# Layer 0 of a three-layer interaction network: its last chunk in one matmul, and its input by way of a scratch in DRAM

### What is the reference?

```python
def _cin_layer(X0, Xi, W, b):              # X0: (batch, 39, 16)
    Wr = W.reshape(H, F0_, Fi)             # H = 128
    return jnp.einsum('hjk,bjd,bkd->bhd', Wr, X0, Xi) + b[None, :, None]

e = jnp.stack([tbl_0[ids[:, 0]], ..., tbl_38[ids[:, 38]]], axis=1)   # the X0 of 1024 samples
Xi = X0
for W, b in [(W0, b0), (W1, b1), (W2, b2)]:
    Xi = _cin_layer(X0, Xi, W, b)
    res.append(Xi.sum(axis=2))
z = jnp.concatenate(res, axis=1)           # then dense_ctx, and three dense layers
```

### Which lines change?

Layer 0's 780 pairs of fields still make 39 rows for each of 20 shifts, in seven chunks. The 39 rows of the shift by 18 are now spread over partitions that were unused (four chunks have 128 rows in place of 117; some rows of the shifts by 10 and 11 move too). The last chunk keeps the shift by 19 alone, three times over: its high part against the low weights, its high part again, against the high weights, and its low part, which VectorE writes over rows 64 to 102. One matmul takes all three. For this the weights are loaded in 14 pieces for each of the two arrays, in place of one.

x0 of a group is stored to a scratch in DRAM, five fields a store, with 20 fields repeated behind the 39. From there one load makes the three copies of x0, and one load makes three shifts of a chunk. The first block's chunks are still loaded from SBUF, in three to five pieces a chunk (18 on SyncE, 9 on ScalarE; 14 and 6 before).

```diff
-ROWS_AT = {(1 + i // 7, i % 7): range(5 * i, min(5 * i + 5, NF)) for i in range(8)}
+FIVES = [range(5 * i, min(5 * i + 5, NF)) for i in range(8)]
+STORES = [(f, 0) for f in FIVES] + [(f, NF) for f in FIVES[:4]]
+STORES_AT = {(1, i): STORES[2 * i:2 * i + 2] for i in range(6)}
+X0_AT = (2, 0)
...
+REST = CHUNKS0 - 1
+EXTRA = P - ROWS0
+EXTRA_AT = {1: 18, 2: 21, 4: 28, 5: 29}
+LOW_ROWS = slice(64, 64 + NF)
+def loads0(c):
+    if c == REST:
+        return [(i * NF, 19, NF) for i in range(3)]
+    pieces = []
+    for i in range(3):
+        s = 3 * c + i
+        if s == 10:
+            pieces += [(i * NF, s, 32), (i * NF + 32, 11, 7)]
+        elif s == 11:
+            pieces += [(i * NF, s, 28), (i * NF + 28, 10, 11)]
+        else:
+            pieces.append((i * NF, s, NF))
+    if c in EXTRA_AT:
+        pieces.append((ROWS0, EXTRA_AT[c], EXTRA))
+    return pieces
+def later_loads0(c):
+    if c == REST:
+        return ((0, 19, NF, 3, 0),)
+    if any(3 * c + i in (10, 11) for i in range(3)):
+        return [(r, s, n, 1, 0) for r, s, n in loads0(c)]
+    pieces = [(0, 3 * c, NF, 3, 1)]
+    if c in EXTRA_AT:
+        pieces.append((ROWS0, EXTRA_AT[c], EXTRA, 1, 0))
+    return pieces
...
+        x0_rows = nc.dram_tensor("x0_rows", (GROUPS, NF + SHIFTS, GCOLS), F32, kind="Internal").ap()
...
+            def copy_first_x0():
+                sp.wait_ge(s_x0, ROUNDS)
+                later = slice(COLS, GCOLS)
+                sp.dma_start(x0_rows[0, 0:NF, :], x0[0][0:NF, :]).then_inc(s_x0rows[0], 16)
+                sp.dma_start(x0_rows[0, NF:NF + SHIFTS, :], x0[0][0:SHIFTS, :]).then_inc(s_x0rows[0], 16)
+                for i, n in ((1, NF), (2, NF), (3, EXTRA)):
+                    sp.dma_start(x0[0][i * NF:i * NF + n, later], x0[0][0:n, later]).then_inc(s_x0full[0], 16)
+            def store_rows(g, fields, row):
                 sp.wait_ge(s_gathered[g % 2], 16 * NF * ((g + 1) // 2))
-                for f in fields:
-                    sp.dma_start(x0[g % 2][f:f + 1, :].rearrange("o (b d) -> o b d", d=D),
-                                 gathered[g % 2][:, f, :]).then_inc(s_x0rows[g % 2], 16)
+                sp.dma_start(x0_rows[g, row + fields.start:row + fields.stop, :].rearrange("f (b d) -> b f d", d=D),
+                             gathered[g % 2][:, fields.start:fields.stop, :]).then_inc(s_x0rows[g % 2], 16)
+            def load_x0(g):
+                sp.wait_ge(s_x0rows[g % 2], x0_rows_count(g))
...
+                sp.dma_start(x0[g % 2][0:ROWS0, :],
+                             rows_of_fields(g, 0, NF, everything, copies=3)).then_inc(s_x0full[g % 2], 16)
+                sp.dma_start(x0[g % 2][ROWS0:P, :],
+                             rows_of_fields(g, 0, EXTRA, everything)).then_inc(s_x0full[g % 2], 16)
...
             def load_shifted(k):
...
-                for i, s in enumerate(shifts0(c)):
-                    sp.dma_start(x0_shifted[i * NF:(i + 1) * NF, k % SLOTS, :],
-                                 x0[g % 2][s:s + NF, blk * COLS:(blk + 1) * COLS]).then_inc(s_shifted[k % SLOTS], 16)
...
+                if c == 0 and (blk == 0 or m == 1):
+                    sp.wait_ge(s_x0rows[g % 2], x0_rows_count(g))
+                sp.wait_ge(s_prods, k - SLOTS + 1)
+                for r, s, n, copies, step in later_loads0(c):
+                    sp.dma_start(x0_shifted[r:r + n * copies, k % SLOTS, :],
+                                 rows_of_fields(g, s, n, slice(blk * COLS, (blk + 1) * COLS), copies,
+                                                step)).then_inc(s_shifted[k % SLOTS], 16)
+            def load_w0(raw, name):
+                for c in (slice(0, 3), slice(4, REST)):
+                    sp.dma_start(raw[0:ROWS0, c, :], t[name][:, c, :]).then_inc(s_w0, 16)
+                for row, c, row0, c0, n in MOVED_WEIGHTS:
+                    sp.dma_start(raw[row:row + n, c, :], t[name][row0:row0 + n, c0, :]).then_inc(s_w0, 16)
...
-            sp.dma_start(w0_raw, t["w0"]).then_inc(s_w0, 16)
-            sp.dma_start(w0_mirror, t["w0_mirror"]).then_inc(s_w0, 16)
...
+            sp.wait_ge(s_w0zero, 2)
+            load_w0(w0_raw, "w0")
+            load_w0(w0_mirror, "w0_mirror")
             sp.dma_start(w1_raw[:, 0:NF, :], t["w1"]).then_inc(s_w1, 16)
...
-                r = rows0(c)
-                dve.tensor_tensor(prods_lo[k % 2][0:r, :], prods[k % 2][0:r, :], prods_hi[k % 2][0:r, :].bitcast(F32),
+                r = LOW_ROWS if c == REST else slice(0, rows0(c))
+                out = prods_hi if c == REST else prods_lo
+                dve.tensor_tensor(out[k % 2][r, :], prods[k % 2][r, :], prods_hi[k % 2][r, :].bitcast(F32),
                                   ALU.subtract).then_inc(s_low, 1)
...
+            dve.wait_ge(s_w0lo, 1)
+            dve.tensor_copy(w0_hi[0:NF, REST, :], w0_lo[0:NF, REST, :].bitcast(F32)).then_inc(s_w0rest, 1)
...
-                pe.matmul(ps_x1[:], w0_hi[0:r, c, :], prods_hi[k % 2][0:r, :], start=(c == 0), stop=False)
-                pe.matmul(ps_x1[:], w0_lo[0:r, c, :], prods_hi[k % 2][0:r, :], start=False, stop=False)
+                if c != REST:
+                    pe.matmul(ps_x1[:], w0_hi[0:r, c, :], prods_hi[k % 2][0:r, :], start=(c == 0), stop=False)
+                    pe.matmul(ps_x1[:], w0_lo[0:r, c, :], prods_hi[k % 2][0:r, :], start=False, stop=False)
                 pe.wait_ge(s_low, k + 1)
-                pe.matmul(ps_x1[:], w0_hi[0:r, c, :], prods_lo[k % 2][0:r, :], start=False,
-                          stop=(c == CHUNKS0 - 1)).then_inc(s_l0, 1)
+                pe.matmul(ps_x1[:], w0_hi[0:r, c, :], (prods_hi if c == REST else prods_lo)[k % 2][0:r, :],
+                          start=False, stop=(c == REST)).then_inc(s_l0, 1)
```

More of the change, by code:

```diff
@@ L68 @@
 Z2_AT = {5 + i: range(13 * i, 13 * i + 13) for i in range(3)}
-def shifts0(c):
-    return range(3 * c, min(3 * c + 3, SHIFTS))
-def rows0(c):
-    return NF * len(shifts0(c))
+REST = CHUNKS0 - 1
[26 more added lines that the diff above has]
+    return pieces
+def rows0(c):
+    return P if c in EXTRA_AT else ROWS0
+MOVED_WEIGHTS = (
+    (0, 3, 0, 3, 71), (71, 3, 32, REST, 7), (78, 3, 78, 3, 28), (106, 3, 2 * NF, REST, 1), (107, 3, 11, REST, 10),
+    (0, REST, NF, REST, NF), (NF, REST, NF, REST, NF), (2 * NF, REST, NF, REST, NF),
+    (ROWS0, 1, 0, REST, EXTRA), (ROWS0, 2, 21, REST, EXTRA),
+    (ROWS0, 4, 2 * NF + 28, 3, EXTRA), (ROWS0 + 3, 5, NF + 32, 3, 7),
+)
+W0_LOADS = 2 + len(MOVED_WEIGHTS)
 def terms_before(c, chunks):
@@ L97, in build @@
         w2 = sb("w2", [P, NF, H])
-        w0_hi = sb("w0_hi", [ROWS0, CHUNKS0, H], F32R)
-        w0_lo = sb("w0_lo", [ROWS0, CHUNKS0, H], F32R)
+        w0_hi = sb("w0_hi", [P, CHUNKS0, H], F32R)
+        w0_lo = sb("w0_lo", [P, CHUNKS0, H], F32R)
         ident = sb("ident", [P, P])
@@ L113, in build @@
         ids = sb("ids", [P, GROUPS, NF], I32)
+        x0_rows = nc.dram_tensor("x0_rows", (GROUPS, NF + SHIFTS, GCOLS), F32, kind="Internal").ap()
         gathered = [sb(f"gathered{i}", [P, NF, D]) for i in range(2)]
-        x0 = [sb(f"x0_{i}", [ROWS0, GCOLS]) for i in range(2)]
-        x0_shifted = sb("x0_shifted", [ROWS0, SLOTS, COLS])
+        x0 = [sb(f"x0_{i}", [P, GCOLS]) for i in range(2)]
+        x0_shifted = sb("x0_shifted", [P, SLOTS, COLS])
         x0_t = [sb(f"x0_t{i}", [P, TILES, NP2]) for i in range(2)]
@@ L121, in build @@
         x2 = sb("x2", [P, TILES, H])
-        prods = [sb(f"prods{i}", [ROWS0, COLS]) for i in range(2)]
-        prods_hi = [sb(f"prods_hi{i}", [ROWS0, COLS], F32R) for i in range(2)]
-        prods_lo = [sb(f"prods_lo{i}", [ROWS0, COLS], F32R) for i in range(2)]
+        prods = [sb(f"prods{i}", [P, COLS]) for i in range(2)]
+        prods_hi = [sb(f"prods_hi{i}", [P, COLS], F32R) for i in range(2)]
+        prods_lo = [sb(f"prods_lo{i}", [P, COLS], F32R) for i in range(2)]
         x1_hi = [sb(f"x1_hi{i}", [P, COLS], F32R) for i in range(2)]
@@ L129, in build @@
         terms = [[sb(f"terms{i}{q}", [P, TERMS + 2, H]) for q in range(2)] for i in range(2)]
-        w0_raw, w0_mirror = (x[0:ROWS0, 0:CHUNKS0, :] for x in terms[0])
-        rows = terms[1][0][0:BLOCK].rearrange("p u h -> p (u h)")[:, 0:ROWS0 * D].rearrange("p (r d) -> p r d", d=D)
+        w0_raw, w0_mirror = (x[:, 0:CHUNKS0, :] for x in terms[0])
+        rows = terms[1][0][0:BLOCK].rearrange("p u h -> p (u h)")[:, 0:P * D].rearrange("p (r d) -> p r d", d=D)
         pair_sums = sb("pair_sums", [P, NP2, GROUP])
@@ L159, in build @@
         s_w0lo = sem("w0_lo_ready")
+        s_w0rest = sem("w0_rest_ready")
+        s_w0zero = sem("w0_rows_zeroed")
         s_bsum = sem("bias_sums_ready")
@@ L168, in build @@
         s_x0rows = [sem(f"x0_rows{i}_stored") for i in range(2)]
-        s_x0full = [sem(f"x0_copies{i}_loaded") for i in range(2)]
+        s_x0full = [sem(f"x0_{i}_loaded") for i in range(2)]
         s_shifted = [sem(f"x0_shifted{i}_loaded") for i in range(SLOTS)]
@@ L224, in first_turned, with x0_count, rows_of_fields @@
```

(69 more changed lines are left out.)

### What does the profiler show before the change?

How to read it: one execution, slowest core, us unless ns; L and a number is a source line. 1 busy time by engine, 2 the same in 40 slices (tenths; PEclk the granted TensorE clock), 3 DMA queues, 4 the chain that set the end, 5 groups by cost and what they waited for, 6 DMA issues and landing times.

```text
span 1291.1 us, 24212 instructions
## 1 busy us (share of the span) xinstructions
PE 1242.8 (96%) x6963; PEld 1026.3 (79%) x6963; DVE 1006.2 (78%) x2968; ACT 946.5 (73%) x3076; POOL 939.5 (73%) x978
## 2 busy tenths in 40 slices
PE   2598999999999999999999999999999999999998
PEld 1477888888878888888887888888888888888877
DVE  2088999958997689967899588976899678885873
ACT  3076888858887688867888578875888678885873
POOL 7777899957998588966889578985889445552471
PEclk9689999999999999999999999999999999999999
DMA  6146666655665467636656556654666356654350
GB/s 241 33 104 129 122 139 140 128 100 104 148 131 118 84 137 153 137 75 122 143 119 128 108 106 143 135 117 84 140 148 136 74 117 146 129 127 104 70 108 2
DMA packets 107425, 152.73 MB, mean 118 GB/s; under 512 B 57640, under 2 KB 63024, under 8 KB 107036
## 3 DMA queue, kind: packets, MB, share of 16 engines
q0 software_dynamic: 28128, 85.16, 35.8%
q1 hardware_dynamic: 78852, 65.55, 19.1%
q10 hardware_dynamic: 312, 0.48, 0.1%
HBM read 10.22 MB, written 0.00 MB: 8 GB/s over the span
## 4 chain that ended last, share of the span: by engine, by line
PE 89%; POOL 6%; issue 2%; DVE 1%; DMA 1%; ACT 0%; DVEq 0%
PE part L828 22%; PE part L832 21%; PE part L829 21%; POOL gathered L364 6%; PE ps_top L871 5%; PE ps_x L806 4%; PE ps_x L803 4%; PE ps_x L804 4%; PE part L838 2%; PE ps_top L883 1%; PE ps_top L934 1%; PE ps_misc L789 1%; DVE terms L704 1%; DMA terms<-terms 1%; PE ps_top L884 0%
## 5 line engine op out<-in xcount | busy, mean ns | idle before, releaser
L532 ACT ACTIVATE terms<-part,x_t 128x128 f32<-128x128 f32 x2560 | 695.3, 385 | 243.6 <-PE part L832 235.7
L704 DVE SCALAR_TENSOR_TENSOR terms<-part,x_t,terms 128x128 f32<-128x128 f32 x2304 | 634.6, 341 | 169.8 <-PE part L832 166.5
L828 PE MATMUL part<-w_hi,x_hi 128*128 128x512 f32 (+1 forms) x1280 | 510.8, 399 | 5.1 <-ACT terms L532 2.9
L832 PE MATMUL part<-w_hi,x_lo 128*128 128x512 f32 (+1 forms) x1280 | 498.4, 389 | 0.0
L829 PE MATMUL part<-w_lo,x_hi 128*128 128x512 f32 (+1 forms) x1280 | 497.7, 389 | 0.0
L364 POOL DMA_INDIRECT gathered<-in_tbl,ids x312 | 362.6, 1162 | 74.7 <-issue 67.2
L828 PEld LDWEIGHTS part<-w_hi,x_hi 128*128 128x128 f32 x1280 | 241.2, 188 | 67.3 <-DVE terms L704 7.9
L832 PEld LDWEIGHTS part<-w_hi,x_lo 128*128 128x128 f32 x1280 | 241.1, 188 | 52.4 <-DVE x_lo L672 0.3
L829 PEld LDWEIGHTS part<-w_lo,x_hi 128*128 128x128 f32 x1280 | 242.2, 189 | 46.9
L385 POOL TENSOR_TENSOR terms<-terms 128x640 f32<-128x640 f32 x126 | 197.7, 1577 | 88.7 <-DVE prods L659 72.4
L667 DVE TENSOR_TENSOR prods_lo<-prods,prods_hi 117x512 fp32r<-117x512 f32 (+1 forms) x224 | 169.2, 755 | 2.5 <-ACT prods_hi L501 2.4
(11 more groups left out here) (86 smaller groups left out, 930.3 us busy)
## 6 DMA issues: line engine op xcount, KB each, us to landing
terms<-terms POOLq DMA_DIRECT2D x126, 640.0 KB, 6.0
x_shifted<-x SPq DMA_DIRECT2D x634, 78.0 KB
gathered<-in_tbl,ids POOLq DMA_INDIRECT x312, 2.3
x<-x SPq DMA_DIRECT2D x62, 78.0 KB
x<-gathered SPq DMA_DIRECT2D x273, 8.0 KB
pair_sums<-in_w SPq DMA_DIRECT2D x1, 2496.0 KB, 9.9
w<-in_w SPq DMA_DIRECT2D x1, 2496.0 KB
wt<-in_wt SPq DMA_DIRECT2D x1, 768.0 KB
```

What stands on the lines that cost most here:

```text
L532: ins = act.activation(terms[p][q][:, unit(i), :], part[:, k * H:(k + 1) * H], ACT.Copy, scale=x0_t[n % 2][:, 2 * p + q, j:j + 1])
L704: dve.scalar_tensor_tensor(out=total, in0=part_of(n, p, c, q)[:, k * H:(k + 1) * H], scalar=x0_t[n % 2][:, 2 * p + q, j:j + 1], in1=bias1[ ...
L828: pe.matmul(out, hi, w1_hi[:, f, :], start=True, stop=False)
L832: pe.matmul(out, lo, w1_hi[:, f, :], start=False, stop=True).then_inc(s_part, 1)
```

### How fast was the old version?

| | before |
|---|---|
| median of 3 runs | 1295.28 us (1294.45 to 1295.49) |
| the profiled execution's own time | 1292.95 us |
| its span | 1291.1 us |
| busy: TensorE matmul, weight load | 1242.8 us (96%), 1026.3 us (79%) |
| busy: VectorE, ScalarE, GpSimd | 1006.2 us (78%), 946.5 us (73%), 939.5 us (73%) |
| mean granted TensorE clock | 0.988 of full speed |

### Faster or slower?

New time over old: 1.0298, so slower.

| | before | after |
|---|---|---|
| median | 1294.87 us | 1332.21 us (1330.01 to 1335.03) |
| span of the profiled execution | 1291.1 us | 1333.2 us |
| matmuls | 6963 | 6899 |
| mean granted TensorE clock | 0.988 | 0.977 |

The ratio is 1.0298, with a 95% interval of 1.0285 to 1.0311. The forecast was 1285 us, in 1279.5 to 1290.5.

What follows compares the result with a forecast made beforehand. The prediction took TensorE to bound the kernel behind the start and summed 1295.3 - 14.3 (saved matmuls) + 4 (longer start) = 1285.0 us, with 1279.5 to 1290.5 us in 8 cases of 10.

Steps and rivals of the forecast that it cites:

- TensorE bounds the kernel, and a matmul is worth the distance of 0.23 us: Layer 0's last chunk, behind the start: two matmuls less in each of 31 blocks, 62 x 0.23 = 14.3 us less.
- The start costs about 4 us, all on the path: First block: more loads on SyncE (3.7 us) and ScalarE (3.1 us) before the first products, about 4 us more.
- this part stays hidden: Start: 28 loads of w0 push w1 back by some 12.5 us, hidden in ScalarE's idle time with 5 us to spare.
- In the steady part, SyncE issues far fewer loads: Steady part: SyncE issues far fewer loads; no time was entered in the sum for it.
- five slots lie ahead of the products: Steady part: the grown DRAM stores have most of a block to land, with five slots ahead; no time entered.
- The way to slower that was named: SyncE's queue held by small DRAM stores or the whole-group load, 28 us over seven groups, about 1313 us; slower: chance 0.08.

Runs made afterwards that it cites:

- the matmul part alone: The change with x0 and the shifts loaded from SBUF to SBUF, field by field, as in the kernel before: 1366.77 us, ratio 1.0554.

### Why was the prediction wrong?

The main cause: the change puts three shifts of x0 into one load from the scratch in DRAM, and such a load, described as three copies of 39 rows, runs on three of the 16 DMA engines. A chunk of shifts then takes 39 packets of 0.083 us on each, 3.2 us, and the products of a block come 3.3 us apart. So the loads hardly gain a lead on the products, the load of a whole group's x0, also on three engines, uses up what lead there is, and VectorE, and behind it TensorE, waits: 49.7 us for the shifts, in 17 places. With the same rows loaded 39 at a time, both for x0 and for the shifts, the kernel took 1282.26 us against 1332.21 us. With the shifts alone cut it took 1283.88 us, which is 48 of the 50 us; with x0 alone cut, 1306.94 us. With each of the shifts' loads of 39 rows cut into 37 and 2 it took 2485.32 us, and with 36 and 3, the same number of loads, 1284.79 us.

**TensorE bounds the kernel, and a matmul is worth the distance of 0.23 us: right where the loads keep up.** Between 700 and 900 us TensorE is busy for 194.94 us after the change, and for all 200.00 us with all loads cut to 39 rows. With all loads cut, the first matmul of layer 1 of the third block starts at 148.65 us (before: 147.26 us) and that of the last block at 1226.06 us (before: 1236.04 us). Those 29 blocks took 1077.41 us in place of 1088.78 us, 0.39 us less each; 26 of them are 0.35 to 0.58 us shorter, about as 2 x 0.23 says, and three are not. That is 11.4 us. The last block took the same, 55.1 us. So the kernel with the loads cut, 1282.26 us, lies where the forecast had this one.

**The start costs about 4 us, all on the path: right in kind, too high.** With all loads cut the third block starts 1.4 us later, 2.3 us without the 0.9 us that two blocks had saved by then. The load of w1, behind the 28 pieces of w0, is issued at 14.26 us in place of 4.36 us, and ScalarE still idles before the gathered rows, so this part stays hidden, as forecast. The timeline of the start, after the change:

```profile
14.26 0.36 SPq L397 DMA_DIRECT2D pair_sums<-in_w  x1
...
42.15 1.40 ACT L565 ACTIVATE terms<-gathered 32x1440 f32<-32x1440 f32 x1 [9.27 <-DMA gathered<-in_tbl,ids]
```

**"In the steady part, SyncE issues far fewer loads", and five slots lie ahead of the products: this step failed.** It counted issues and never asked how long a load takes once it is issued, and so the sum had no term for it. That term measured 50 us, 1332.21 less 1282.26. The loads are fewer, 465 in place of 620 behind the first block, but SyncE spends more time on them: 742 us in place of 609 us, and 482 us for 837 loads with all of them cut to 39 rows. An issue of 234 KB takes 0.71 us (median) where three of 78 KB took 3 x 0.74 us before; but an issue behind it is held up, as the longest times show (ns, shortest/median/longest; before, after, and with all loads cut):

```profile
L305 SPq DMA_DIRECT2D x_shifted<-x x634: 743/744/2912, 57.4 to 1209.7; - x159
L378 SPq DMA_DIRECT2D x_shifted<-x_rows x465: 303/705/10792, 78.8 to 1251.5; - x155
L371 SPq DMA_DIRECT2D x_shifted<-x_rows x837: 297/370/3080, 79.2 to 1201.0; - x168
```

The five slots are not much of a lead either: a block lasts 34 us or more, but its seven products come within twelve of the twenty steps, 3.3 us apart, so five slots last 16 us. The lead was used up in the first blocks and on the loads of x0. Against the kernel with all loads cut, the third blocks of the seven groups, in which x0 of the next group is loaded, lost 38.3 us (17.3 us of it in the first group, where the stall also left the clock at 1.2 GHz for a while), the start and the first two blocks 4.1 us, all others together 9.6 us.

**The way to slower that was named: in part what happened, without its reason.** It said that small stores to DRAM, or the whole-group load behind them, would hold SyncE's queue for longer than five slots last, at a price of 28 us, 1313 us in all. The stores did not: after the change x0's loads wait for them for next to nothing (us in total, times, longest):

```profile
SPq L357 <- DMA x_rows<-gathered: 6.2, 7, 1.0
```

The queue was held all the same: the whole-group load's packets took 19.3 to 23.2 us each time, and soon behind it one issue held SyncE for 5.9 to 10.8 us in each of the seven groups. Elsewhere, beside GpSimd's fold, issues of the shifts took up to 9.9 us. But neither the stores nor the size of the whole-group load is the reason. Cut to 39 rows together with the shifts, it took 6.5 to 8.6 us, and no product waited for the shifts behind it. Left whole, with only the shifts cut, it still took 13.2 to 17.8 us, yet no issue behind it took over 1.4 us, and the kernel took no measurable time more (1283.88 against 1282.26 us). Cut while the shifts stayed three to a load, it left the kernel at 1306.94 us. So SyncE's queue is held where the shifts' own loads run on three engines.

By the Trainium skill (DMA: Bandwidth & Descriptors, section "Rules for kernel authors") an outermost dimension of copies smaller than 16 confines the whole DMA to at most as many engines. The measured share agrees: 3.2 engines busy with three copies. The rule could have been applied to the diff, where the 3 stands written in front of the 39.

### What carries over to other kernels?

Fewer DMA issues are not cheaper transfers: before loads are merged, look at the outermost count of the merged access pattern, and ask how long the load then takes against the distance at which its data is used. A low DMA share (0.20 here) while an engine waits for a load, with a far higher one (1.04) moments later, was here the mark of a transfer on too few engines, and so was an issue that took 10.8 us where others took 0.3. And slots give a lead only if a load is faster than its use; here it was not, and most of the loss showed at the next large transfer, which was the smaller part of the cause.

### What did the runs show of the hardware?

- The count of rows alone took the kernel from 1284.79 us (36 + 3 rows a load) to 2485.32 us (37 + 2), with the same bytes in the same number of loads.
- The number of 4-byte packets goes with the number of engines that a load uses: 193 loads of three copies, cut into 579 of 39 rows, brought 6948 more, which is 579 x 13 - 193 x 3.
- A load on few engines holds up the queue that issued it: the issue of 2 rows behind a load of 37 took 2.56 us (median), that of 3 rows behind 36 took 0.28 us.
- With the loads on three engines, GpSimd's fold of 640 KB landed after 12.1 us (median) where it took 6.0 us before and 5.8 us with the loads cut to 39 rows. With 36 + 3 rows it took 8.8 us, though the kernel was as fast.
- An issue of 39 rows of 2 KB on SyncE took 0.74 us from SBUF and 0.37 us from DRAM (medians). With the matmul part alone, on loads from SBUF, SyncE's issues were 33% of the chain that ended last, and the kernel took 1366.77 us.
